# Reciprocals through DRAM, moved row sums, a reordered setup and ACT norming in a transformer layer on one core

## Chip, cores and metric

One NeuronCore of a Trainium2 chip runs one program. The metric is the device time of an execution in microseconds (us); a profile is one execution taken by the hardware profiler. Engines: PE (TensorE; PEld are its weight loads), DVE (VectorE), ACT (ScalarE), POOL (GpSimd), SP (SyncE, which here issues DMAs).

## What is computed

For x of 16 batches, 512 tokens, 128 features, in float32:

```python
x = x + layernorm(attention(layernorm(x)))   # 16 query heads, 4 key/value heads of 64, rope,
                                             # q, k, v and output projections with a rank-8 addition W + 2 B A
x = x + layernorm(experts(layernorm(x)))     # softmax router, top 8 of 64 experts (hidden 32),
                                             # plus 2 shared experts (hidden 256), silu
layernorm(x) = (x - mean) / sqrt(var + 1e-5)
```

## The kernel before

The program has four stages. **Setup** folds the rank-8 additions into the weights, splits them into a high and a low half (fp32r, a value rounded to fewer bits, and the rest; a product is then three fast products), and prepares batch 0. **Attention** handles 16 batches. A short **handover** finishes batch 15 and starts the experts. **Experts** handles the 16 batches again.

Attention: a batch `b` is a `slot` of 16 periods `r` (t = 16 b + r). A period works on one pair of heads and two of its four key tiles, so a pair takes two periods. The order is written out by hand in each engine's `slot`. PE does per period: `scores_t` (transposed scores with the row maxima subtracted, 16 products; lines 1325 to 1331), a job of `prepare` (a projection tile of the next batch, lines 1279 to 1281, in twelve of the periods), `scores` five periods ahead for the maxima (line 1302), `attend(t - 1)` (probabilities times values, line 1343), every second period `row_sums` (sums of the probabilities, line 1355), and a `turn` (transpose of a rope result, line 1286). Projections, turns and maxima share one PSUM bank, `ps_prep`: the next may begin when DVE and ACT have read the last. A projected tile goes through DVE's two rope products (lines 915 and 921, and the copy of the values to `v_sb`, line 919, between them), POOL's `rotate`, PE's turn, ACT's high half and DVE's low half (lines 931 and 935). ACT does the exponentials (line 709), DVE the maxima (line 945, 1.2 us each, two per period), POOL the additions of the probabilities before the row sums (`add_probs`, lines 612, 616 and 619, 2.4 us each, three per two periods).

The attention output of batch b-1 is finished in slot b: `inverse` takes the reciprocals of the row sums in period 1 (line 949), ACT and DVE split them (`inverse_hi`, `inverse_lo`), PE spreads them over the partitions of `ps_post` by a product with `sel` (`spread_inverse`, line 1370, two products per pair, in periods 2 to 5), DVE multiplies (`scale_out`, line 961), ACT and POOL make the halves (`out_hi`, `out_low`, periods 5 to 12), and PE projects (`project`, lines 1380 to 1382, periods 6 to 13; in batches 1 to 14 some together with the input projection, `project_halves`). Then come a norm and the residual, and the result is stored to DRAM as x1. The last slot also splits the expert weights on DVE (`split_weights`, lines 1091 and 1093) and routes batch 0.

Experts: a slot has 20 chunks of 128 hidden units (16 routed, 4 shared). PE does `down(b, c)` and `up(b, c + 7)`, three products of 512 columns each; ACT does silu (line 760) and the high half (line 770), DVE multiplies by the routing weights (line 1055), POOL makes the low half (`gate_lo`, line 634). The routing of batches b+1 and b+2 runs between them at chunks given by the table `ROUTER_AT`: statistics (DVE), rstd (POOL), norm (`norm_xe_out`, four DVE instructions of line 888), `turn_xe` (line 1428), a split (`split_x`), logits, softmax, top 8, `turn_weights` (line 1441), copies, and a trip through DRAM that lays each expert's weight on its partitions (`store_rows`, `load_wides`). The output goes through `turn_ye` (line 1477).

Of the kernel before, what the change touches and what calls it, by code (L numbers as in the profile page):

```python
# [11 lines left out]
P = 128  # L12
# [32 lines left out]
def layer_program(nc, ctx, args, x1_dram, weight_dram, out):  # L45
    (x, Wq, Wk, Wv, Wo, qA, qB, kA, kB, vA, vB, oA, oB, router_w, router_b,
     w1, b1, w2, b2, sw1, sb1, sw2, sb2, cos_t, sin_t, ident_d, sel_d, sel_m_d, one_hot_d, low_rows_d) = args
# [15 lines left out]
    ROUND_LAG = 2  # L63
    GATED, SPLITS = 5, 8
# [44 lines left out]
    wo_hi = sb("wo_hi", [P, PAIRS, D], F32R)  # L109
    wo_lo = sb("wo_lo", [P, PAIRS, D], F32R)  # L110
    o_hi = sb("o_hi", [P, 2, S], F32R)
# [4 lines left out]
    sel = sb("sel", [P, PAIRS, 2, P], F32R)  # L116
    sel_max = sb("sel_max", [P, GP, P], F32R)
    one_hot = sb("one_hot", [P, PAIRS, 32])
    low_rows = sb("low_rows", [P, 1])
# [3 lines left out]
    inv_hi = sb("inv_hi", [P, S // 2], F32R)  # L123
    inv_split = sb("inv_split", [P, S // 2], F32R)
# [9 lines left out]
    eps = sb("eps", [P, TT])  # L134

# [3 lines left out]
    def over(start, *tensors):  # L139
# [63 lines left out]
    w_raw, b_raw, wo_raw = over(  # L203
        at_probs,
        ("w_raw", [P, OCH, P], F32),
        ("b_raw", [P, OCH + 1, RANK], F32),
        ("wo_raw", [P, PAIRS * P], F32))
    w_fold, sel_raw, sel_max_raw = over(
        at_k0 + 16384,
        ("w_fold", [P, 3, 512], F32),  # L210
        ("sel_raw", [P, PAIRS, 2, P], F32),
# [5 lines left out]
    wo_fold = o_t[:, 0:2, :]  # L217
# [10 lines left out]
    ps_y = [ps_out, ps_post]  # L228

# [4 lines left out]
    w_loaded = sem("w_loaded")  # L234
    wo_loaded = sem("wo_loaded")
    set_pe = sem("set_pe")
# [25 lines left out]
    roped = sem("roped")  # L262
    rope_sum = sem("rope_sum")
# [3 lines left out]
    spread_done = sem("spread_done")  # L267
    y_turned = sem("y_turned")
    inv_done = sem("inv_done")
    inv_hi_done = sem("inv_hi_done")  # L270
    inv_lo_done = sem("inv_lo_done")
# [21 lines left out]
    norm_dve = sem("norm_dve")  # L293
# [82 lines left out]
    INV_HI = 1  # L376
    SPREAD = 2
# [14 lines left out]
    def spread_bank(pair, alone):  # L392
        return half_bank[pair % 4] if alone else ps_post[:]


    def lora_of(o):
# [6 lines left out]
    ROUTER_FIRST = {"rstd": 0, "stats": 0, "norm0": 0, "norm1": 0, "norm2": 1, "norm3": 1, "turn": 2, "split": 3,  # L403
                    "logits": 4, "shift": 4, "exp": 5, "top": 6, "match": 6, "pick": 7, "weigh": 7,
                    "turn_weights": 8, "copy": 9}
    COPIES_W = 4
    Y_COPIED, Y_TURN, Y_STATS, Y_NORM, Y_SUM = 0, 3, 5, 8, 13
    ROUTE_PE = 3
    ROUTE = 8

# [1253 lines left out]
```

## Time and profile before

| what | value |
|---|---|
| three runs | 2431.98, 2435.25 (median), 2436.52 us |
| profiled execution | 2436.09 us, span 2434.3 us |
| PE busy | 2283.1 us (94%), 13430 products |
| PEld busy | 1350.4 us (55%) |
| DVE busy | 1639.1 us (67%), 2770 instructions |
| ACT busy | 1282.1 us (53%), 1851 |
| POOL busy | 1836.5 us (75%), 1350 |
| mean granted TensorE clock | 0.980 of 2.4 GHz |
| chain that ended last | PE 72%, ACT 10%, DVE 8%, POOL 5%, issue 5% |
| setup, attention, handover, experts | about 0 to 87, 87 to 1852, 1852 to 1912, 1912 to 2434 us |

The span runs from the first to the last instruction; the execution's time has 1.8 us around it. Busy shares are means over four stages with different limits, so the rows below are taken stage by stage.

### The profile page before, as it was taken

The page shows a single profiled execution, that of the slowest core. Times are in us where ns is not written, and L with a number is a line of the kernel's source. Part 1 is how long each engine was busy: PE and PEld are TensorE (multiplying, and loading weights), DVE is VectorE, ACT ScalarE, POOL GpSimd, SP SyncE. Part 2 cuts the span into 40 slices and gives each one's busy share as a digit, 9 for nine tenths or more (in the row PEclk, how much of TensorE's full clock was granted, in tenths as well). Part 3 has the DMA queues.
Part 4 walks back from the last instruction along what each step waited for, and adds up shares of the span by engine and source line. Part 5 has one row for each costly group of instructions (what it writes and reads, how often), then busy time and mean ns, then how long its engine had stood idle before and what let it go on. Part 6 is the DMA issues. An engine that isn't in the chain of part 4 may idle for free.

```text
span 2434.3 us, 36445 instructions
## 1 busy us (share of the span) xinstructions
PE 2283.1 (94%) x13430; PEld 1350.4 (55%) x13430; DVE 1639.1 (67%) x2770; ACT 1282.1 (53%) x1851; POOL 1836.5 (75%) x1350
## 2 busy tenths in 40 slices
PE   7799999999999999999999999999997799999998
PEld 5445555555555555555555555555544677777776
DVE  3657666676757575666657576666676588888885
ACT  1244444444444444444444444444444587888876
POOL 2477877777787878787777878787766588888888
PEclk7899999999999999999999999999999899999999
DMA  2000000000000000000000000000103366666673
GB/s 59 5 1 10 1 14 5 10 14 1 14 1 14 1 14 1 14 14 1 14 1 14 1 14 1 14 1 10 45 12 96 97 176 182 151 154 159 173 178 100
DMA packets 100493, 108.70 MB, mean 45 GB/s; under 512 B 8358, under 2 KB 62676, under 8 KB 100188
## 3 DMA queue, kind: packets, MB, share of 16 engines
q1 hardware_dynamic: 98524, 105.01, 16.7%
q8 instruction: 108, 1.77, 0.3%
q10 hardware_dynamic: 1792, 1.36, 0.2%
q14 instruction: 69, 0.57, 0.1%
HBM read 89.57 MB, written 16.78 MB: 44 GB/s over the span
## 4 chain that ended last, share of the span: by engine, by line
PE 72%; ACT 10%; DVE 8%; POOL 5%; issue 5%; DVEq 0%; DMA 0%; POOLq 0%; SPq 0%; ACTq 0%
PE ps_out L1343 19%; ACT probs L709 9%; PE ps_pair L1302 6%; PE ps_pair L1325 6%; PE ps_prep L1286 4%; PE ps_pair L1331 4%; PE ps_pair L1327 4%; PE ps_pair L1329 4%; POOL gated_lo L634 3%; PE ps_sum L1355 3%; PE ps_post L1408 2%; DVE x_norm L888 2%; PE ps_prep L1308 2%; PE ps_post L1370 1%; PE ps_prep L1279 1%
## 5 line engine op out<-in xcount | busy, mean ns | idle before, releaser
L945 DVE TENSOR_REDUCE neg_max<-ps_pair 128x2 f32<-128x1024 f32 x512 | 609.0, 1219 | 262.4 <-PE ps_pair L1302 262.4
L709 ACT ACTIVATE probs<-ps_pair 128x1024 f32<-128x1024 f32 x512 | 501.8, 1026 | 214.6 <-PE ps_pair L1331 212.7
L1343 PE MATMUL ps_out<-probs,v_sb 128*64 128x512 f32 x2048 | 498.1, 607 | 0.0
L634 POOL TENSOR_TENSOR gated_lo<-gated,gated_hi 128x512 fp32r<-128x512 f32 x320 | 420.6, 1344 | 91.6 <-ACT gated_hi L770 77.3
L616 POOL TENSOR_TENSOR probs_sum<-probs_sum,probs 128x1024 f32<-128x1024 f32 x128 | 304.2, 2377 | 193.7 <-ACT probs L709 193.7
L612 POOL TENSOR_TENSOR probs_sum<-probs 128x1024 f32<-128x1024 f32 x128 | 304.4, 2378 | 162.5 <-ACT probs L709 162.5
L619 POOL TENSOR_TENSOR probs_sum<-probs_sum,probs 128x1024 f32<-128x1024 f32 x128 | 303.3, 2370 | 18.9 <-POOL probs_sum L616 0.9
L1302 PE MATMUL ps_pair<-k_pair,q_block 64*128 64x512 f32 x1024 | 221.1, 466 | 38.5 <-ACT probs L709 30.2
L1343 PEld LDWEIGHTS ps_out<-probs,v_sb 128*64 128x64 f32 x2048 | 124.8, 136 | 221.8 <-issue 221.6
L719 ACT ACTIVATE o_t<-ps_out 128x512 f32<-128x512 f32 x128 | 76.4, 597 | 313.2 <-PE ps_out L1343 313.2
L1325 PE MATMUL ps_pair<-q_block,k_pair 64*128 64x512 f32 x1024 | 230.7, 447 | 8.3 <-DVE neg_max L945 8.3
L1331 PE MATMUL ps_pair<-max_rows,sel_max 64*128 64x512 f32 x1024 | 203.9, 394 | 0.0
L1327 PE MATMUL ps_pair<-q_block,k_pair 64*128 64x512 f32 x1024 | 203.4, 393 | 0.0
L1329 PE MATMUL ps_pair<-q_block,k_pair 64*128 64x512 f32 x1024 | 202.7, 392 | 0.0
L770 ACT ACTIVATE gated_hi<-gated 128x512 fp32r<-128x512 f32 x320 | 200.4, 627 | 0.1
L1302 PEld LDWEIGHTS ps_pair<-k_pair,q_block 64*128 64x128 f32 x1024 | 96.0, 185 | 159.0 <-ACT probs L709 70.7
L760 ACT ACTIVATE ps_pair<-ps_pair,bias_cols 128x512 f32<-128x512 f32 x208 | 137.4, 661 | 77.1 <-PE ps_pair L1456 76.1
L626 POOL TENSOR_TENSOR o_lo<-o_t,o_hi 128x512 fp32r<-128x512 f32 x128 | 165.3, 1292 | 8.3 <-ACT o_hi L730 8.1
L696 ACT ACTIVATE q_block<-ps_prep 128x512 fp32r<-128x512 f32 x120 | 71.8, 599 | 182.8 <-PE ps_prep L1286 182.8
L915 DVE TENSOR_TENSOR rope_c<-ps_prep,cos_sb 128x256 f32<-128x256 f32 (+1 forms) x180 | 107.7, 598 | 77.0 <-PE ps_prep L1281 65.3
L961 DVE TENSOR_TENSOR o_t<-o_t,ps_post 128x512 f32<-128x512 f32 x120 | 82.4, 686 | 108.5 <-PE ps_post L1370 108.5
L1055 DVE TENSOR_TENSOR gated<-ps_pair,wide_rest 128x512 f32<-128x512 f32 x144 | 96.5, 678 | 81.5 <-ACT ps_pair L760 81.5
(215 smaller groups left out, 4609.0 us busy)
## 6 DMA issues: line engine op xcount, KB each, us to landing
wide_rest<-routing_weights SPq DMA_DIRECT2D x192, 256.0 KB, 6.8
wide_first<-routing_weights SPq DMA_DIRECT2D x64, 256.0 KB, 3.9
routing_weights<-weight_rows SPq DMA_DIRECT2D x16, 512.0 KB, 4.2
x_in<-in_L_attn_x_dram SPq DMA_DIRECT2D x16, 256.0 KB, 3.3
x_again<-in_L_attn_x_dram SPq DMA_DIRECT2D x16, 256.0 KB, 3.5
x_after_attention<-y_t SPq DMA_DIRECT2D x16, 256.0 KB, 2.4
x_in<-x_after_attention SPq DMA_DIRECT2D x16, 256.0 KB, 9.1
xe_again<-x_after_attention SPq DMA_DIRECT2D x16, 256.0 KB, 9.3
```

The costliest lines, as they stand in the source:

```text
L612: nc.gpsimd.tensor_tensor(total, probs[:, at, :, :], probs[:, at + 1, :, :], ALU.add).then_inc(add_done, 1)
L616: nc.gpsimd.tensor_tensor(total, total, probs[:, at, :, :], ALU.add).then_inc(half_added, 1)
L619: nc.gpsimd.tensor_tensor(total, total, probs[:, at + 1, :, :], ALU.add).then_inc(add_done, 1)
L634: nc.gpsimd.tensor_tensor(gated_lo[:, g % SPLITS, :], gated[:, g % GATED, :], gated_hi[:, g % SPLITS, :].bitcast(F32), ALU.subtract).then_ ...
L709: nc.scalar.activation(probs[:, s % 4, :, :], ps_pair[s % 2][:], ACT.Exp).then_inc(exp_done, 1)
L945: nc.vector.reduce_max(neg_max[:, group % 2, qt, pair % GP:P:HD], ps_pair[i][:], AX_X, negate=True).then_inc(max_done, 1)
L1302: last = mm(ps_pair[i][:, j, :], q[rows, qt * P:(qt + 1) * P], k[rows, pair // GP, 0, :], start=True, stop=True)
L1325: mm(ps_pair[i][:, j, :], k[rows, 0, :], q_hi[rows, :], start=True, stop=False)
L1327: mm(ps_pair[i][:, j, :], k[rows, 0, :], q_lo[rows, :], start=False, stop=False)
L1329: mm(ps_pair[i][:, j, :], k[rows, 1, :], q_hi[rows, :], start=False, stop=False)
L1331: last = mm(ps_pair[i][:, j, :], sel_max[rows, pair % GP, :], max_rows[rows, t // 4 % 2, :], start=False, stop=True)
L1343: last = mm(ps_out[HD * j:HD * j + HD, :], v_sb[b % 2][:, kt, kv * HD:(kv + 1) * HD], probs[:, s % 4, j, :], start=(kt == 0), stop=(kt == ...
```

## The change

Its parts, in the order of the program:

- Setup: the weights are transposed by `turn`, the rank-8 parts are made by four wide products (512, 512, 256 and 256 columns), ACT copies them into `w_fold` and DVE adds the transposed weights (`fold`). Keys and values (n = 2) go first. The output weights' fold moves into periods 1 to 5 of batch 0 (`prepare_wo`).
- Reciprocals: no split, no `sel`. SP stores them to DRAM (`store_inverse`, four DMAs, each value eight times) and loads them back, spread over the partitions, per pair of heads (`load_inverse`, 256 KB, a ring of four). DVE's `scale_out` reads them in SBUF, one per period, in periods 4 to 11, behind the maxima. SP does this after `load_x` and before `load_x_again` and `store_x1`.
- Every second `row_sums` (t % 4 == 3) stands between `scores_t` and the preparation, instead of at the end of the period before.
- The copy of the values stands behind the first maximum (`copy_values`).
- POOL's `out_low` stands between the two additions of an odd period.
- Handover: the first four `up` and their activations stand ahead of the last projections; the first rows of routing weights are stored before the last slot ends.
- Experts: DVE computes `xe_shift = -mean * rstd`, ACT norms with it as bias; the router's stages and `turn_ye` move by up to two chunks.

```diff
-    def spread_at(r, side):
-        pair = 2 * (r - SPREAD) + (side == 4)
-        return pair if 0 <= pair < PAIRS else None
...
-    ROUTER_AT = {"rstd": -15, "stats": -14, "norm0": -11, "norm1": -10, "norm2": -9, "norm3": -8, "turn": -6, "split": -5,
+    ROUTER_AT = {"rstd": -15, "stats": -14, "bias": -11, "norm": -11, "turn": -5, "split": -5,
                  "logits": -3, "shift": -2, "exp": -1, "top": 1, "match": 2, "pick": 2, "weigh": 3,
-                 "turn_weights": 5, "copy": 5}
+                 "turn_weights": 7, "copy": 7}
...
-    Y_COPIED, Y_TURN, Y_STATS, Y_NORM, Y_SUM = 0, 3, 5, 8, 13
+    Y_COPIED, Y_TURN, Y_STATS, Y_NORM, Y_SUM = 0, 4, 5, 8, 13
...
-    A_STATS, A_NORM, A_TURN, A_LOGITS, A_SHIFT, A_PICK, A_TURN_W = 10, 11, 12, 12, 13, 14, 15
+    A_STATS, A_NORM, A_TURN, A_LOGITS, A_SHIFT, A_PICK, A_TURN_W = 9, 10, 12, 12, 13, 13, 14
...
+        def store_inverse(a):
+            sp.wait_ge(inv_done, a + 1)
+            for k in range(4):
+                rows = inv_sum[32 * k:32 * k + PAIRS, :].unsqueeze(1).to_broadcast([PAIRS, COPIES, S // 2])
+                sp.dma_start(inverse_dram[a, :, k // 2, :, (k % 2) * (S // 2):(k % 2 + 1) * (S // 2)], rows).then_inc(inv_stored, 16)
+
+        def load_inverse(a, pair):
+            n = a * PAIRS + pair
+            if pair == 0:
+                sp.wait_ge(inv_stored, 4 * 16 * (a + 1))
+            if n >= INV_RING:
+                sp.wait_ge(scaled, n - INV_RING + 1)
+            source = inverse_dram[a, pair].rearrange("j c s -> (j c) s").unsqueeze(1).to_broadcast([2 * COPIES, HD // COPIES, S])
+            sp.dma_start(inv_wide[:, n % INV_RING, :], source).then_inc(inv_loaded[pair], 16)
...
+        def norm_xe_out(c):
+            act.wait_ge(xe_shifted, c.nth(1, 1))
+            if c.has(ROUTE_PE, 1 - ROUTE_PE):
+                act.wait_ge(prep_pe2, c.nth(ROUTE_PE, 1 - ROUTE_PE))
+            for t in range(TT):
+                last = nc.scalar.activation(x_norm[:, t, :], x_in[:, t, :], ACT.Identity, bias=xe_shift[:, t:t + 1], scale=rstd[:, 2, t:t + 1])
+            last.then_inc(norm_act, 1)
...
-        def scale_out(a, pair, alone=False):
+        def scale_out(a, pair):
             n = a * PAIRS + pair
-            dve.wait_ge(spread_done, n + 1)
+            dve.wait_ge(inv_loaded[pair], 16 * (a + 1))
             dve.wait_ge(o_copied, n + 1)
-            nc.vector.tensor_tensor(o_t[:, n % O_RING, :], o_t[:, n % O_RING, :], spread_bank(pair, alone), ALU.mult).then_inc(scaled, 1)
+            nc.vector.tensor_tensor(o_t[:, n % O_RING, :], o_t[:, n % O_RING, :], inv_wide[:, n % INV_RING, :], ALU.mult).then_inc(scaled, 1)
...
+                elif kind == "proj":
+                    copy_values(c, n)
                 if t + AHEAD < ALL:
                     maxima(2 * (t + AHEAD) + 1)
-                if b > 0 and r == INV_HI:
-                    inverse_lo(b - 1)
+                if b > 0 and SCALE <= r < SCALE + PAIRS:
+                    scale_out(b - 1, r - SCALE)
...
-                if b > 0 and spread_at(r, 1) is not None:
-                    spread_inverse(b - 1, spread_at(r, 1))
                 if b == NB - 1:
                     ahead(r, 1)
+                if t % 4 == 3:
+                    row_sums(t // 2 - 1)
...
-                if t % 2 == 0 and t > 0:
+                if t % 4 == 0 and t > 0:
                     row_sums(t // 2 - 1)
                 prepare(t, 3)
+                if b == 0:
+                    prepare_wo(r)
...
+        for n in FOLD_ORDER:
+            if n == 2:
+                mm(ps_sum[:, 0:256], lora_a[:, 1, :], o_flat[:, 8 * P:10 * P], start=True, stop=True)
+                last = mm(ps_sum[:, 256:512], lora_a[:, 2, :], o_flat[:, 10 * P:12 * P], start=True, stop=True)
+            else:
+                last = mm(rank_bank[n], lora_a[:, 0, :], o_flat[:, 4 * n * P:(4 * n + 4) * P], start=True, stop=True)
+            last.then_inc(set_pe, 1)
```

## Rows read from the trace of the kernel before

**Rows 1.** By stretch: length, busy PE, PEld, DVE, ACT, POOL, clock, DMA, GB/s.

```profile
194.00:1745.00 1551.00, 1512.74 (x9738) 806.05 (x9738) 1014.59 (x1457) 736.23 (x989) 1202.46 (x838) 1.00 0.03 7
...
1912.00:2434.00 522.00, 475.96 (x2165) 378.96 (x2163) 406.29 (x963) 408.73 (x666) 436.00 (x364) 0.99 0.63 159
```

**Rows 2.** Timeline of PE, attention batch 8; start, us taken, line, count, idle before.

```profile
969.02 0.50 PE L1325 MATMUL ps_pair<-q_block,k_pair 64*128 64x512 f32 x2
...
976.62 0.50 PE L1325 MATMUL ps_pair<-q_block,k_pair 64*128 64x512 f32 x2 [0.48 <-DVE neg_max L945]
...
982.95 0.50 PE L1325 MATMUL ps_pair<-q_block,k_pair 64*128 64x512 f32 x2
...
990.08 0.50 PE L1325 MATMUL ps_pair<-q_block,k_pair 64*128 64x512 f32 x2
...
1003.40 0.50 PE L1370 MATMUL ps_post<-inv_split,sel 128*128 128x256 f32 x2
1003.83 0.49 PE L1325 MATMUL ps_pair<-q_block,k_pair 64*128 64x512 f32 x2
...
1005.89 0.51 PE L1370 MATMUL ps_post<-inv_split,sel 128*128 128x256 f32 x2
1006.24 0.39 PE L1279 MATMUL ps_prep<-wqkv_hi,xt_hi 128*128 128x512 f32 x1
...
1079.89 0.50 PE L1325 MATMUL ps_pair<-q_block,k_pair 64*128 64x512 f32 x2
```

**Rows 3.** Who waited for whom, whole execution; total us, times, longest.

```profile
PE ps_pair L1302 <- ACT probs L709: 30.2, 112, 0.4
...
PE ps_prep L1441 <- DVE weight_split L1031: 29.1, 15, 7.0
...
PE ps_prep L1428 <- DVE x_norm L888: 19.0, 15, 7.7
```

**Rows 4.** Timeline of PE in the setup.

```profile
14.67 0.49 PE L1568 MATMUL ps_pair<-ident,w_raw 128*128 128x128 f32 x2 [1.79 <-ACT o_t L838]
...
33.01 0.80 PE L1279 MATMUL ps_pair<-wqkv_hi,xt_hi 128*128 128x512 f32 x1 [1.93 <-DVE wqkv_lo L1195]
...
44.60 0.90 PE L1286 MATMUL ps_pair<-ident,rope_s 128*128 128x128 f32 x3
...
71.92 0.80 PE L1302 MATMUL ps_pair<-k_pair,q_block 64*128 64x512 f32 x2 [1.41 <-DVE q_block L931]
```

**Rows 5.** Timeline of DVE at the start of attention batch 8.

```profile
974.67 0.42 DVE L919 COPY v_sb<-ps_prep 128x256 f32<-128x256 f32 x1 [2.17 <-PE ps_out L1343]
```

**Rows 6.** Timeline of DVE and POOL in the last attention batch.

```profile
1776.01 0.69 DVE L1093 TENSOR_TENSOR w_lo<-w_sb,w_hi 128x512 fp32r<-128x512 f32 x1
...
1784.12 1.65 DVE L1093 TENSOR_TENSOR w_lo<-w_sb,w_hi 128x512 fp32r<-128x512 f32 x1
...
1783.76 1.46 POOL L626 TENSOR_TENSOR o_lo<-o_t,o_hi 128x512 fp32r<-128x512 f32 x1
```

**Rows 7.** DMA issues of the page; count, KB, median us to landing.

```profile
wide_first<-routing_weights SPq DMA_DIRECT2D x64, 256.0 KB, 3.9
```

**Rows 8.** Timeline of DVE and PE between attention and experts.

```profile
1852.67 1.76 DVE L949 RECIPROCAL inv_sum<-ps_sum 128x256 f32<-128x256 f32 x1 [0.59 <-PE ps_sum L1355]
...
1858.83 0.77 PE L1380 MATMUL ps_post<-o_hi,wo_hi 128*128 128x512 f32 x1 [2.05 <-POOL o_lo L626]
...
1891.17 1.11 PE L1428 MATMUL ps_prep<-ident,x_norm 128*128 128x128 f32 x4 [7.70 <-DVE x_norm L888]
```

**Rows 9.** Groups by shape; busy us, mean ns, idle before and its end.

```profile
L634 POOL TENSOR_TENSOR gated_lo<-gated,gated_hi 128x512 fp32r<-128x512 f32 x320 | 420.6, 1344 | 91.6 <-ACT gated_hi L770 77.3 <-PE ps_out L1472 12.4
...
L1477 PE MATMUL ps_post<-ident,ye_t 128*128 128x128 f32 x32 | 5.3, 287 | 4.0 <-DVE ye_t L1061 4.0
...
L1477 PE MATMUL ps_out<-ident,ye_t 128*128 128x128 f32 x32 | 5.2, 285 | 3.2 <-DVE ye_t L1061 3.2
```

**Rows 10.** Timeline of DVE in the middle of the expert stage.

```profile
2220.53 4.89 DVE L888 TENSOR_SCALAR x_norm<-x_in,mean_var,rstd 128x128 f32<-128x128 f32 x4
```

More of the change, by code:

```diff
@@ L545, in slot @@
                 load_experts()
+            if not first:
+                inverses(b.const - 1)
+            if not left:
                 load_first_x1()
@@ L548, in slot @@
                 load_x_again(b.plus(-1))
+            if not left:
+                store_first_rows()
+            if not first:
                 store_x1(b.plus(-1))
@@ L645, in slot @@
                     rstd_of(2, Batch(0), norm_stat, norm_rstd, norm_chain, 1)
-                add_probs(t)
-                if b > 0 and O_SPLIT <= r < O_SPLIT + PAIRS:
-                    out_low(b - 1, r - O_SPLIT)
+                low = (b - 1, r - O_SPLIT) if b > 0 and O_SPLIT <= r < O_SPLIT + PAIRS else None
+                add_probs(t, between=low)
+                if low and t % 2 == 0:
+                    out_low(*low)
                 kind, c, n = job_at(t, 1)
@@ L859, in _ @@
         y_norm(NB - 2)
-        inverse_hi(NB - 1)
         copy_out(NB * PAIRS - 1)
+        act.wait_ge(set_act2, 1)
+        act.wait_ge(set_dve2, 1)
+        for c in range(EARLY):
+            activate(Batch(0), c)
         for pair in range(PAIRS):
@@ L1415, in project_halves, with prepare_wo @@
                 last_out.then_inc(half_projected, 1)
+        def prepare_wo(r):
+            if WO_RANK <= r < WO_RANK + 2:
+                half = r - WO_RANK
+                if half:
+                    pe.wait_ge(wo_dve, half)
+                mm(ps_post[:], lora_b[:, OCH, :], oa_raw[:, half * 512:half * 512 + 512], start=True, stop=True).then_inc(wo_pe, 1)
+            if WO_TURN <= r < WO_TURN + 2:
+                half = r - WO_TURN
+                pe.wait_ge(wo_dve, half + 2)
+                for o in range(4):
+                    last = turn(ps_post[:, o * P:(o + 1) * P], wo_sum[:, half, o * P:(o + 1) * P], ident[:])
+                last.then_inc(wo_pe, 1)
         def turn_y(a):
@@ L1572, in _ @@
-        pe.wait_ge(set_dve, 7)
-        for job in first_jobs[1:]:
-            if job == ("turn", 0):
-                pe.wait_ge(wo_loaded, 16)
-                for o in range(PAIRS):
-                    out = (ps_out, ps_post)[o // 4][:, o % 4 * P:(o % 4 + 1) * P]
-                    mm(out, wo_raw[:, o * P:(o + 1) * P], ident[:], start=True, stop=False)
-                    last = mm(out, oa_raw[:, o * P:(o + 1) * P], lora_b[:, OCH, :], start=False, stop=True)
-                last.then_inc(set_pe, 1)
+        pe.wait_ge(b_loaded, 4 * 16)
@@ L1630, in tiled @@
         return np.ascontiguousarray(a.astype(np.float32).reshape(seq // P, P, HALF).transpose(1, 0, 2))
[L1631 to L1637 removed]
+    pairs = NQ // 2
     sel_max = np.zeros((P, pairs // NKV, P), np.float32)
```

373 lines of the change are left out of this document (202 added, 171 removed).

## The prediction, made before the change was run

> **What bounds the kernel now.** I read the busy times by stretch first, since this program is three programs in a row (attention for 16 batches, a handover, experts for 16 batches) and an average over them says little. In attention TensorE is busy 1512.7 of 1551 us at a granted clock of 1.00 (its upper level, 2.4 GHz); POOL is busy 78%, DVE 65%, ACT 47% [rows 1]. What leaves TensorE's queue there is gained in full, as long as nobody else gets late. The timeline of TensorE shows a rigid pattern: the scores of batch 8 begin at 969.02, those of batch 9 at 1079.89, so 110.87 us for a batch of 16 periods [rows 2]. In the expert stage TensorE is busy 476 of 522 us, POOL 436, ACT 409, DVE 406 [rows 1]: four engines within 15%, so a gain on one soon meets the next. The list of waits then names TensorE's holes [rows 3]. The setup is a chain through all engines and is read from TensorE's timeline [rows 4].
>
> **The change part by part.**
>
> Setup. TensorE starts the weight fold at 14.67; the first projection comes at 33.01; the output weights' fold then holds the first turn until 44.60, and the first scores stand at 71.92 [rows 4]. After the change the 24 products of 128 columns and their 24 of rank 8 become 12 transposes and four wide products, and DVE adds the two. So half of the passes that fill the 18.3 us from 14.67 to 33.01 go, and the transposes can run while ACT still scales the rank factors; I take 12 us off (9 is half, 15 if nothing but the wide products were left). The output fold (first projection done about 35, turn at 44.60) goes into four periods of batch 0; of its 9 us I count 7, since the turn must also wait for DVE and POOL. Against it, four weight splits and the statistics of batch 1 move into the DVE-bound loop behind: +3. And batch 0 now carries two products of 512 columns in two passes and eight transposes, +3, less a batch's share of the waits below, which gives about 4 back. **Net -17**, between -8 and -22.
>
> Spreading the reciprocals. Two products of line 1370 leave TensorE eight times per batch. What one pair occupies is read from starts: 1003.40 to 1003.83 and 1005.89 to 1006.24, 0.43 and 0.35 us [rows 2], 0.39 on average: 8 x 0.39 = 3.1 us per batch.
>
> Value copies. In period 0 DVE's copy to v_sb stands between the two rope products and waits 2.17 us for the last attend of the old batch [rows 5], with the maxima behind it. Period 0 takes 7.60 us (969.02 to 976.62); period 2, the same work plus two spreads, takes 7.13 (982.95 to 990.08), so 6.35 without them [rows 2]. The copy now stands behind the first maximum: 1.25 us per batch.
>
> Row sums. TensorE waits 30.2 us, 112 times, with line 1302 for ACT's exponentials [rows 3], seven times per batch, where no projection stands between. Every second group of row sums moves just there: 30.2/16 = 1.9 us per batch, less some 0.7 for more changes of tile shape around them: 1.2.
>
> Together 5.55 us per batch if nothing else gets late. **What is new and can be late** is the scaling. It read the factor from PSUM; now both inputs are in SBUF, and POOL adds all the time. The rows have the nearest case, the subtraction of line 1093 with two SBUF inputs: 0.69 us at 1776.01, but 1.65 at 1784.12, ending just after POOL's 1.46 us instruction from 1783.76 [rows 6]. The DVE instruction stands until POOL's is over. The Trainium skill says the same in "SBUF — State Buffer", in its rules on the port pair that DVE and GpSimd share: a tensor_tensor whose inputs are both in SBUF shuts POOL's reads out or is shut out, for a whole instruction. A price of 0.69 for each scaling would follow only if that rule did not hold. So a scaling costs from 0.69 to about 3 us; I take 1.7. It stands after both maxima, thus delays first the low half of the next turn, which frees the single ps_prep bank for the next projection. That is tight where a turn ends a period whose DVE work was late: periods 5 and 9, where the pair would be ready some 1 us after TensorE wants it; at 7 and 11 DVE has no rope work and is free earlier. So +2.0 per batch, between 0 and 4. **Net -3.55 per batch, 14 batches: -50**, between -22 and -78. ACT's copy and DVE's split of the reciprocals go too; they were off the path.
>
> The DMAs that replace the spread: four stores and eight loads of 256 KB per batch on SP's queue. The same broadcast load lands in 3.9 us [rows 7]; reciprocals are ready in period 1, scaling starts at the end of period 4, three periods or some 20 us later, so stores and loads (about 8 us) are covered. If that cover went, DVE would stop in front of the maxima. x_again and x1 queue behind the last loads until period 8 and are wanted a batch later. POOL's reordered out_low adds 1.3 us ahead of every second sum; the probabilities' ring has a period in hand: 0.
>
> Last attention batch. Spreads and waits go as above, but DVE has weight splits, scalings and maxima, all but the maxima open to POOL. I set **0**, between -8 and +8.
>
> Handover. Now: reciprocal at 1852.67, first projection at 1858.83 [rows 8]. New: reciprocal done at 1854.4, store and load each up to 3.9 us [rows 7], then scaling (0.69), ACT's copy and POOL's low half (up to 1.46 [rows 6]), some 2.3: 1864.5, 5.5 later. Four expert products run meanwhile, which gives back 3, but they then wait for POOL's low halves, which come after the projections. The transpose of batch 1 that waits 7.70 us [rows 8] comes one chunk (some 1.5 us: 481 us over about 16 x 20 chunks) later and hangs on the same POOL queue. **+4.5**, between -2 and +12.
>
> Experts. TensorE waits 29.1 us for weight_split, 7.0 of it once in the handover, and 19.0 for x_norm, 7.7 of it the one in the handover [rows 3]; before the output transposes it waits 3.2 + 4.0 [rows 9]. That leaves 22.1 + 11.3 + 7.2 = 40.6 us. Turning the weights two chunks later (3 us, against waits of 22.1/14 = 1.6) takes the first; ACT norming without POOL's interference takes the second (four DVE passes took 4.89 us at 2220.53 [rows 10]); one chunk more takes the third. Costs: the split of x now has two chunks, not three, between transpose and logits, about 0.3 per batch, 4; the wide loads of the next batch start as much later, before a use some five chunks off, with a store of 512 KB and a first load between: just in time, 0. POOL, busy 436 of 522 us, would be busy 436 of 481, and it too must make good what it waits for ACT (77.3 us before its low halves [rows 9]), so I leave 6 of the gain to POOL. ACT's norming waits for DVE's shift with the activations of the next chunks queued behind it; TensorE works seven chunks after them, so a wait of one chunk costs 0. **-31**, between -8 and -41.
>
> Sum: -17 - 50 + 0 + 4.5 - 31 = -93.5 against the profiled execution's 2436.1 (span 2434.3): 2342.6, rounded 2342. That execution is 0.8 above the median of the runs, which I let stand in the range.
>
> **The rivals.**
>
> B, the port costs TensorE nothing: DVE is only 65% busy in attention and its delays die out in the slack. 14 x 2.0 = 28 more: 2314. Against it: the bank is single. 0.17.
>
> C, POOL becomes the bound of the experts: 84% busy now, and it idles mainly for ACT, whose table loads and new norms stay. The gain there falls from 31 to 8: 2365. 0.17.
>
> D, the last batch and the handover cost their upper bounds, because the reciprocals' round trip through DRAM is bare there: 8 + 7.5 more: 2358. 0.11.
>
> E, slower: each of eight scalings per batch stands a whole POOL addition (2.4 us) and the maxima behind it are late every time. At 1.7 us of TensorE per scaling: 15 x 13.6 = 204 on top of the gains without stall, 2342 - 28 + 204 = 2518. It decides from about 120/(15 x 8) = 1 us per scaling. The standing itself is seen [rows 6]; against the price speaks that only two to four of eight scalings have a bank behind them. 0.03.
>
> F, the change does not do what it says: ACT's norming waits for DVE's shift, which needs POOL's rstd, so the hole before the transpose only moves. Gain less 11: 2353, inside the forecast's range. It shares the forecast's chance.
>
> **How the numbers follow.** Forecast 0.52, B 0.17, C 0.17, D 0.11, E 0.03. The range reaches to B's and the setup's good ends (2342 - 28 - 5 - 10 = 2299) and to C with a further batch-wise loss (2365 + 25 = 2390): 2298 to 2390. A change of 0.2% (4.9 us) is about what a measurement of this kernel can tell. Only E ends on the other side, and I take 0.01 each from the rest for no change and for trouble not named: faster 0.95, same 0.01, slower 0.04.
>
> **What would show it.** Right: the first scores near 55; batch starts 107.3 us apart; period 0 near 6.4; waits of line 1302 for ACT near zero; a new wait of the projection for q_block or k_pair after periods 5 and 9; scalings with a mean of 1.3 us or more; expert batches 2 us shorter, waits for weight_split and x_norm gone outside the handover. Wrong: batches at 110 us or more, scalings of 0.69 throughout, or POOL's low halves ahead of TensorE's holes in every expert batch.

## The result, and the profile after

| | before | after |
|---|---|---|
| median of 4 runs each | 2434.54 us | 2404.77 us |
| ratio, 95% interval | | 0.9878 (0.9861 to 0.9895) |
| profiled execution, its span | 2436.09, 2434.3 | 2404.53, 2402.7 |

The change saves 29.8 us; 93.5 was forecast, and the range ended at 2390. So the first reading is by stage, from the same marks in TensorE's timeline of both kernels: the scores that open a batch, the last row sums, the first product of an expert batch.

| stage | before | after | difference | forecast |
|---|---|---|---|---|
| to the scores that open batch 1 | 193.0 | 170.3 | -22.7 | -17 |
| attention batches 1 to 14 | 1551.5 | 1514.0 | -37.5 | -50 |
| last attention batch, to its row sums | 108.1 | 110.5 | +2.4 | 0 |
| to the first product of the second expert batch | 68.1 | 74.1 | +6.0 | +4.5 |
| the experts behind it | 513.6 | 533.8 | +20.2 | -31 |

The sum is -31.6, as the spans have it. The middle three stages came out inside their bounds and the setup 0.7 past its better one. The experts came out on the other side: 35.33 us for a batch instead of 33.64.

The attention stretch and the last 522 us, by stretch, with the columns of [rows 1]:

```profile
170.00:1684.00 1514.00, 1470.30 (x9520) 779.64 (x9518) 1078.59 (x1443) 725.83 (x976) 1242.11 (x838) 1.00 0.11 30
1880.00:2402.00 522.00, 469.79 (x2084) 371.81 (x2082) 350.70 (x908) 407.31 (x697) 423.46 (x355) 0.97 0.60 152
```

In the experts DVE does 55 us less than in [rows 1], and nobody does more for it: every engine is less busy in the same 522 us. Work left, time did not; so somebody waits. The waits of the whole execution name him (us in total, times, longest):

```profile
ACT x_norm L791 <- DVE xe_shift L1044: 72.2, 16, 7.8
PE ps_pair L1383 <- ACT probs L749: 19.6, 82, 0.4
PE ps_prep L1477 <- DVE k_pair L986: 17.8, 14, 1.3
PE ps_prep L1518 <- DVE xe_lo L1049: 11.5, 9, 1.6
PE ps_post L1552 <- ACT gated_hi L818: 10.3, 7, 1.5
PE ps_out L1555 <- POOL gated_lo L673: 9.7, 13, 3.1
PE ps_out L1552 <- ACT gated_hi L818: 8.8, 6, 1.5
```

Against [rows 3]: the waits for weight_split are off the list; those for ACT's exponentials fell from 30.2 to 19.6, not to near zero. New are ACT standing 72.2 us for the shift, TensorE's down products waiting for the high halves that ACT makes, and the projection waiting for k_pair, as forecast. One expert batch, timelines of ACT, DVE, POOL and PE:

```profile
2113.23 1.65 ACT L791 ACTIVATE x_norm<-x_in,xe_shift,rstd 128x128 f32<-128x128 f32 x4 [4.47 <-DVE xe_shift L1044]
2114.78 0.67 ACT L808 ACTIVATE gated<-ps_pair,bias_cols 128x512 f32<-128x512 f32 x1
...
2109.31 0.69 DVE L1104 TENSOR_TENSOR weight_t<-ps_prep,weight_t 64x512 fp32r<-64x512 f32 x1
2110.03 0.69 DVE L1112 TENSOR_TENSOR gated<-ps_pair,wide_rest 128x512 f32<-128x512 f32 x1
2110.64 1.35 DVE L935 TENSOR_SCALAR out_sb<-ps_out,mean_var,rstd 128x128 f32<-128x128 f32 x4
2111.92 1.27 DVE L1044 SCALAR_TENSOR_TENSOR xe_shift<-mean_var,rstd 128x4 f32<-128x4 f32 x1
...
2110.64 2.53 POOL L673 TENSOR_TENSOR gated_lo<-gated,gated_hi 128x512 fp32r<-128x512 f32 x2
...
2116.02 0.50 PE L1552 MATMUL ps_post<-gated_hi,w_hi 128*128 128x512 f32 x1 [1.46 <-ACT gated_hi L818]
2117.38 0.50 PE L1555 MATMUL ps_post<-gated_lo,w_hi 128*128 128x512 f32 x1 [0.63 <-POOL gated_lo L673]
2123.39 1.07 PE L1518 MATMUL ps_prep<-router_sb,xe_t 128*128 128x64 f32 x8 [1.62 <-DVE xe_lo L1049]
```

Read it from ACT. ACT comes to the norms at 2108.75 and stands 4.47 us for `xe_shift`. In that time DVE finishes its weight copies, weighs a chunk, norms the output rows and only then makes the shift. The shift has 4 columns and takes 1.27 us; POOL's pair of instructions ends at 2113.17, just before the shift does (2113.19). Behind ACT's norms stand the activations and high halves of the next chunks. TensorE still has work until 2114.56, then stands, and goes on at 2116.02 when ACT has made one more high half.

The setup and the handover, timelines of PE and DVE:

```profile
18.27 0.47 PE L1360 MATMUL ps_pair<-wqkv_hi,xt_hi 128*128 128x512 f32 x1 [1.25 <-DVE wqkv_lo L1262]
...
49.67 0.50 PE L1383 MATMUL ps_pair<-k_pair,q_block 64*128 64x512 f32 x2 [1.41 <-DVE q_block L982]
...
1794.89 1.76 DVE L1002 RECIPROCAL inv_sum<-ps_sum 128x256 f32<-128x256 f32 x1 [0.99 <-PE ps_sum L1436]
...
1805.77 0.69 DVE L1008 TENSOR_TENSOR o_t<-o_t,inv_wide 128x512 f32<-128x512 f32 x1 [3.15 <-DMA inv_wide<-inverse_sums]
...
1809.02 0.77 PE L1447 MATMUL ps_post<-o_hi,wo_hi 128*128 128x512 f32 x1 [7.82 <-POOL o_lo L646]
```

The first projection comes at 18.27 instead of 33.01 and the first scores at 49.67 instead of 71.92 [rows 4]. In the handover the reciprocals need 9.1 us from their end (1796.65) to the first scaling. TensorE's granted clock differs in both stretches too. In the setup it was 0.54 and 0.61 before (15 to 30 and 30 to 45 us) and is 0.77 and 1.00 after. In the handover it was 0.81 before (1853 to 1871) and is 0.57 after (1801 to 1824).

### The profile page after: what moved, and what is told of

Same layout as the page of the kernel before. It is cut to its first block, busy times and chain, and to the rows that moved or that the text cites. A ratio compares the mean times of both kernels' runs of the same rounds, so it can differ in the third digit from the quotient of the medians.

```text
span 2402.7 us, 36076 instructions
## 1 busy us (share of the span) xinstructions
PE 2230.2 (93%) x13126; PEld 1313.3 (55%) x13126; DVE 1656.4 (69%) x2714; ACT 1286.4 (54%) x1899; POOL 1879.1 (78%) x1350
## 3 DMA queue, kind: packets, MB, share of 16 engines
q10 hardware_dynamic: 1792, 1.36, 0.2%
## 4 chain that ended last, share of the span: by engine, by line
PE 60%; DVE 11%; POOL 9%; ACT 9%; issue 9%; DMA 1%; SPq 0%; DVEq 0%; POOLq 0%; ACTq 0%
PE ps_out L1424 17%; POOL gated_lo L673 8%; ACT probs L749 8%; PE ps_pair L1383 6%; PE ps_pair L1406 5%; PE ps_prep L1367 4%; PE ps_pair L1412 3%; PE ps_pair L1408 3%; PE ps_pair L1410 3%; DVE neg_max L996 3%; DVE o_t L1008 3%; PE ps_sum L1436 2%; PE ps_post L1478 2%; PE ps_prep L1360 2%; PE ps_prep L1389 2%
## 5 line engine op out<-in xcount | busy, mean ns | idle before, releaser
L661 POOL TENSOR_TENSOR probs_sum<-probs_sum,probs 128x1024 f32<-128x1024 f32 x128 | 304.5, 2379 | 142.1 <-ACT probs L749 142.1
L666 POOL TENSOR_TENSOR probs_sum<-probs_sum,probs 128x1024 f32<-128x1024 f32 x128 | 319.2, 2494 | 9.8
L1383 PE MATMUL ps_pair<-k_pair,q_block 64*128 64x512 f32 x1024 | 214.9, 463 | 26.8 <-ACT probs L749 19.6
L818 ACT ACTIVATE gated_hi<-gated 128x512 fp32r<-128x512 f32 x320 | 201.2, 630 | 14.7 <-DVE gated L1112 14.2
L1383 PEld LDWEIGHTS ps_pair<-k_pair,q_block 64*128 64x128 f32 x1024 | 95.7, 185 | 144.8 <-issue 74.2
L1008 DVE TENSOR_TENSOR o_t<-o_t,inv_wide 128x512 f32<-128x512 f32 x128 | 170.1, 1330 | 6.8 <-DMA inv_wide<-inverse_sums 6.8
```

The lines of the kernel that those rows point to most:

```text
L661: nc.gpsimd.tensor_tensor(total, total, probs[:, at, :, :], ALU.add).then_inc(half_added, 1)
L666: nc.gpsimd.tensor_tensor(total, total, probs[:, at + 1, :, :], ALU.add).then_inc(add_done, 1)
L1383: last = mm(ps_pair[i][:, j, :], q[rows, qt * P:(qt + 1) * P], k[rows, pair // GP, 0, :], start=True, stop=True)
```

## The experiments

Each edit is to the changed kernel unless said. "Batch" is the mean length of attention batches 2 to 13 or of expert batches 2 to 14, from TensorE's timeline of the profiled execution. A time without an interval is that of a single execution.

**Who delays the experts.** Two edits take ACT's wait away: ACT norms three chunks later, or DVE norms in four passes again.

```diff
-"bias": -11, "norm": -11, "turn": -5,
+"bias": -11, "norm": -8, "turn": -5,
```

> The changed kernel with the ACT norms of the router rows three chunks later. Theory A (ACT stands in front of the norms for DVE's shift, and the activations queued behind it starve TensorE): the wait of x_norm for xe_shift falls from 72 us to under 15, an expert batch falls from 35.4 us to 32.0-33.2, the time from 2404.8 to about 2370 (2362-2380). Theory B (POOL's low halves bound the expert batches): the batch stays above 35.0 and the time within 5 us of 2404.8. Theory C (the moved turn of the weights and of x costs the 1.8 us per batch, not ACT's wait): the batch stays at 34.5-35.4.

Measured: 2390.01 us (ratio 0.9825, 0.9808 to 0.9841), batch 34.07. The waits:

```profile
PE ps_prep L1518 <- DVE xe_lo L1049: 24.5, 15, 2.1
ACT x_norm L791 <- DVE xe_shift L1044: 11.1, 2, 7.8
```

The wait for the shift is gone except in the handover and the time falls by 14.8 us: ACT's wait is a cause. But theory A wanted a batch of 33.2 or less. The mean hides two kinds of batches: six of the thirteen take 32.5 to 33.6 us, the other seven 34.8 or 34.9. TensorE stands 1.8 us before the logits in all of them; in the seven longer ones, and in no other, its granted clock then falls to 0.5 (1.2 GHz, the lower level) for 3.4 us. TensorE's timeline in one of these:

```profile
2112.68 1.35 PE L1518 MATMUL ps_prep<-router_sb,xe_t 128*128 128x64 f32 x8 [1.78 <-DVE xe_lo L1049]
...
2115.21 0.63 PE L1537 MATMUL ps_pair<-xe_hi,w_hi 128*128 128x512 f32 x1
2115.64 0.63 PE L1538 MATMUL ps_pair<-xe_lo,w_hi 128*128 128x512 f32 x1
...
2117.31 0.40 PE L1537 MATMUL ps_pair<-xe_hi,w_hi 128*128 128x512 f32 x1
2117.55 0.39 PE L1538 MATMUL ps_pair<-xe_lo,w_hi 128*128 128x512 f32 x1
```

A product of 512 columns starts 0.43 us after the last one there, and 0.23 us after it once the clock is back. In the changed kernel the clock falls in seven of thirteen batches too, but costs nothing visible: twelve of them take 35.4 us with it or without it.

```diff
-"bias": -11, "norm": -11, "turn": -5,
+"norm0": -11, "norm1": -10, "norm2": -9, "norm3": -8, "turn": -5,
```

> The changed kernel with the router rows normalised by four DVE passes again, at the chunks where the kernel before had them; every other stage as moved by the change. Theory A: the batch falls below the 33.64 us of the kernel before, to 32.2-33.4, since the later turns then bring what they were meant to; time 2365-2378. Theory C: the batch is 34.5-35.4, time above 2392.

Measured: 2377.81 us (0.9768, 0.9754 to 0.9783), batch 33.19. So norming on ACT, as it was placed, cost 27.0 us; theory A is right in this one. The stretch 1900 to 2300 of the two runs, norms on ACT three chunks later and norms on DVE:

```profile
1900.00:2300.00 400.00, 370.98 (x1662) 297.76 (x1661) 276.63 (x728) 331.05 (x565) 334.13 (x280) 0.97 0.65 165
1900.00:2300.00 400.00, 371.21 (x1710) 297.63 (x1709) 335.04 (x794) 325.10 (x531) 344.28 (x290) 1.00 0.66 166
```

In that stretch TensorE stands before the turn of the router rows and the logits for 22.8 us in either run. With the norms on DVE the time is split into two waits (about 1.1 and 0.8 us per batch), and the clock stays at its upper level in all thirteen batches. So with ACT's wait gone, what is left between the two is mainly the clock: 7 x 1.5 = 10.5 us of 13 x 0.88 = 11.4.

The moved turns brought only 0.45 us per batch. The steps of TensorE from chunk to chunk show why. The turn of the weights gained 1.8 us and the output's turn 0.7. The turn of the router rows and the logits lost 1.2 (2.48 us over the plain chunks before, 3.72 here). Another 0.7 is lost at chunk 12 (2.07 us instead of 1.36), where TensorE now waits 0.5 us for POOL's low half. Over all the runs this step (at chunk 11 or 12) is there when the wait for weight_split is gone, and absent when that wait is back (weights turned at 5 or 6, or logits a chunk later): TensorE meets one or the other.

```diff
-"turn_weights": 7, "copy": 7}
+"turn_weights": 5, "copy": 5}
```

> The changed kernel with the turn of the routing weights and DVE's copies of them back at chunk 5. DVE's three copies (2.0 us) then no longer stand right ahead of the shift. Theory A with this as a part of it: the longest-standing wait of ACT for the shift falls from 4.4 to about 2.5 us per batch, the wait for weight_split comes back (1.6 us), so the batch is 34.3-35.2 us and the time 2390-2402. If the copies play no part in it: 35.4 + 1.6 = 37 us and 2427.

Measured: 2419.02 us, batch 36.23. ACT's wait fell from 4.4 to 1.9 us, so the copies do stand in front of the shift; but the wait for weight_split came back at 2.3 us, more than the 1.6 assumed. Between the two expectations, and a loss. Again the mean mixes two kinds: four batches take 34.6 to 35.2 us, as theory A had it and less than the changed kernel's 35.4. The other nine take 35.6 to 37.5, and in each the clock falls to 0.5 for 3.4 us or twice that, in most of them behind the wait for weight_split.

```diff
-"norm": -11, "turn": -5,
+"norm": -11, "turn": -6,
```

> The changed kernel with the turn of the router rows back at six chunks ahead instead of five, norms still on ACT. If the 2.0 us that TensorE stands before the logits (for xe_t and xe_lo) come from the later turn, they fall to under 1 and the batch to 34.2-34.6 us, unless the turn itself then waits for x_norm; if they come from ACT's backlog behind the norms, the batch stays within 0.3 of 35.4.

Measured: 2410.62 us, batch 35.86: the mean is outside both. Nine of the thirteen batches take 35.4 or 35.5 us, though, as in the changed kernel and in the second expectation; three take 37.0 to 38.6, each with a fall of the clock (the last one takes 34.7, as it takes 34.6 there). The wait before the logits grew to 18.8 us in 400 us (8.5 in the changed kernel), and the turn now waits for x_norm too.

**What attention's terms are worth.** First the scaling.

```diff
-nc.vector.tensor_tensor(o_t[:, n % O_RING, :], o_t[:, n % O_RING, :], inv_wide[:, n % INV_RING, :], ALU.mult)
+nc.vector.tensor_tensor(o_t[:, n % O_RING, 0:8], o_t[:, n % O_RING, 0:8], inv_wide[:, n % INV_RING, 0:8], ALU.mult)
```

> The changed kernel with DVE's scaling of each pair cut to 8 of 512 columns, so that most of the rows go on unscaled; all waits and transfers stay. Theory A (the new stall of 1.9 us per batch before the projections of periods 6, 7 and 11 is the scaling standing on POOL's additions): the waits of TensorE for k_pair and q_block are gone, an attention batch falls from 108.2 to 106.1-106.5 us. Theory B (the stall comes from the moved row sums or from POOL's order): the batch stays above 107.5.

Measured: batch 107.31, neither. Only 0.87 us went. The timelines of DVE and POOL say why:

```profile
960.41 1.83 DVE L1008 TENSOR_TENSOR o_t<-o_t,inv_wide 128x8 f32<-128x8 f32 x1
962.16 0.68 DVE L986 TENSOR_TENSOR k_pair<-ps_prep,k_pair 128x512 fp32r<-128x512 f32 x1
...
959.83 2.38 POOL L666 TENSOR_TENSOR probs_sum<-probs_sum,probs 128x1024 f32<-128x1024 f32 x1
```

A scaling of 8 columns takes 1.83 us, because it stands until POOL's addition ends at 962.21. Its own work is not the price; the standing is. The changed kernel has the same picture at full width, with TensorE behind it:

```profile
966.00 2.35 DVE L1008 TENSOR_TENSOR o_t<-o_t,inv_wide 128x512 f32<-128x512 f32 x1
968.27 0.68 DVE L986 TENSOR_TENSOR k_pair<-ps_prep,k_pair 128x512 fp32r<-128x512 f32 x1
...
965.41 2.40 POOL L666 TENSOR_TENSOR probs_sum<-probs_sum,probs 128x1024 f32<-128x1024 f32 x1
...
969.01 0.50 PE L1477 MATMUL ps_prep<-wqkv_hi,xt_hi 64*128 64x512 f32 x1 [1.27 <-DVE k_pair L986]
```

The Trainium skill states this in "SBUF — State Buffer", section "Who interferes with whom": a DVE instruction with two SBUF inputs and a GpSimd one that reads SBUF exclude each other for a whole instruction. The trace agrees, 1.83 us for 8 columns.

Then the order: the low half of the keys needs nothing of the scaling, so it can go first.

```diff
                 kind, c, n = job_at(t - 1, 3)
                 if kind == "turn":
                     stack_lo(c, n)
...
+                if b > 0 and SCALE < r <= SCALE + PAIRS:
+                    scale_out(b - 1, r - SCALE - 1)
...
-                if b > 0 and SCALE <= r < SCALE + PAIRS:
-                    scale_out(b - 1, r - SCALE)
```

> The changed kernel with each scaling moved behind DVE's low half of the turned keys or queries (start of the next period) instead of ahead of it; all work is done. Theory A: only the order matters, since DVE has time: batch 106.1-106.8 us, waits for k_pair and q_block under 0.3 us per batch, 14 batches give 20-29 us, time 2376-2385. Theory B (the port makes DVE late wherever the scaling stands): the stall moves to another wait, batch above 107.7.

Measured: 2381.51 us (0.9784, 0.9768 to 0.98), batch 106.70, as theory A had it. Timeline of DVE:

```profile
955.98 0.69 DVE L986 TENSOR_TENSOR k_pair<-ps_prep,k_pair 128x512 fp32r<-128x512 f32 x1 [0.26 <-ACT k_pair L741]
956.58 1.41 DVE L1008 TENSOR_TENSOR o_t<-o_t,inv_wide 128x512 f32<-128x512 f32 x1
```

The scaling still stands (1.41 us), but the low half that TensorE waits for is ahead of it. The stall cost 108.18 - 106.70 = 1.48 us per batch. The mean scaling fell from 1330 to 1102 ns with the move, still well over the 686 of the kernel before.

```diff
-                if t % 4 == 3:
-                    row_sums(t // 2 - 1)
...
-                if t % 4 == 0 and t > 0:
+                if t % 2 == 0 and t > 0:
                     row_sums(t // 2 - 1)
```

> The changed kernel with the row sums all behind the attend again, none between scores and projection. As forecast: 1.2 us per batch dearer, 109.4. By the trace (TensorE's waits for ACT's exponentials fell only from 25.4 to 16.0 us in 14 batches, 0.7 each): 108.4-109.0. If the moved sums hide nothing: 108.2.

Measured: 2427.58 us, batch 109.59. The moved row sums are worth 1.41 us; my reading of the trace (0.2 to 0.8) was too low. By periods: leaving periods 2, 6, 10 and 14 they free 0.57 us in each; in periods 3 and 15, where no projection stands, they cost nothing, in 7 and 11 they cost 0.5 and 0.4. The hole they fill in 3 and 15 is thus a whole group of sums wide, more than the listed wait of PE for ACT.

```diff
-                elif kind == "proj":
-                    copy_values(c, n)
...
                     rope_products(c, n)
+                    copy_values(c, n)
```

> The changed kernel with DVE's copy of the values back behind the rope products and ahead of the maxima. As forecast 1.25 us per batch, all of it in period 0 (6.74 to 7.6-8.0 us): batch 109.2-109.5 us. If the gain of period 0 came from the row sums instead: period 0 stays under 7.0.

Measured: 2420.65 us, batch 108.97, period 0 at 7.26 (6.73 in the changed kernel) and period 1 at 6.34 (6.12). Behind the rope products the copy costs 0.79 us, less than expected. This edit does not restore the old order, though: in the kernel before the copy stood between the two rope products, and period 0 took 7.60. No run separates the 0.33 us between.

What is left: 110.86 - 106.70 = 4.16 us without the stall, less 1.41 and 0.79, is 1.96. Of it, 0.33 is that rest of period 0. Periods 2 to 5, where the spreads stood, give the spreads 1.6: together they took 27.41 us before and 25.79 with the row sums back in their old place. I tested the spreads in the kernel before.

```diff
-    last = mm(bank[:, half * (S // 2):(half + 1) * (S // 2)], sel[:, pair, half, :], inv_split[:], start=True, stop=True)
+    last = mm(bank[:, half * (S // 2):half * (S // 2) + 16], sel[:, pair, half, :], inv_split[:, 0:16], start=True, stop=True)
```

> The kernel before with each of the two products that spread a pair's reciprocals cut to 16 of 256 columns (most of the scaled rows are then not what they were). If a spread costs TensorE what its starts show, 0.39 us per pair: batch 110.9 to about 108.0. If it fills holes that TensorE has anyway (1.95 us per batch by difference of the other runs), 109.0-109.4; the narrow products still cost something, so a little above that.

Measured: batch 110.42. Narrowing gives 0.44 us in all, and the waits for ACT's exponentials rose from 21.7 to 23.8 us over the same twelve batches. Periods 2 to 5 are 0.10 to 0.13 shorter each. Less than either expectation: two products of 16 columns with their weight loads still stand there, and the run does not say what they cost. It neither confirms nor refutes 1.6; 3.1 is not supported.

**Both corrections, and further places for the router.**

> The changed kernel with both corrections: each scaling behind the stacking, the router rows normalised by DVE. If the two causes are independent (attention 23.3 us, experts 27.0 us by the runs that had one alone): 2404.8 - 23.3 - 27.0 = 2354.5 us, attention batch 106.7, expert batch 33.2. If they share a resource: above 2360.

Measured: 2357.07 us (0.9682, 0.9667 to 0.9696), batches 106.73 and 33.17. The two causes add, to within 2.6 us. This beats both kernels.

```diff
-"rstd": -15, "stats": -14, "norm0": -11, "norm1": -10, "norm2": -9, "norm3": -8, "turn": -5,
+"rstd": -17, "stats": -16, "norm0": -13, "norm1": -12, "norm2": -11, "norm3": -10, "turn": -6,
```

> As the kernel with both corrections, and the statistics, POOL's rstd and the four norms of the router rows two chunks earlier, the turn back at six chunks ahead. Theory A (the router rows come late because their norms stand behind DVE's weight copies at chunk 7): the waits for x_norm and before the logits fall from 1.8 + 1.9 us per batch to 0.3 + 1.2, batch 31.0-31.8, time 2325-2336. If other work of POOL or DVE is the limit: batch above 32.5.

Measured: 2362.17 us (0.9705, 0.9689 to 0.9721), batch 33.23, theory A refused: TensorE still waits 1.1 us for x_norm. DVE's timeline there has no hole over 0.1 us from 2102.0, where an activation of ACT releases it, to the output norms at 2117.1.

```diff
-"logits": -3, "shift": -2, "exp": -1, "top": 1, "match": 2, "pick": 2, "weigh": 3,
+"logits": -2, "shift": -1, "exp": 0, "top": 2, "match": 3, "pick": 3, "weigh": 4,
```

> As the kernel with both corrections, with the logits, their shift, the exponentials and the choice of experts one chunk later, so that three chunks lie between turn and logits again. Forecast's term (one chunk fewer costs 0.3 us) right: batch 32.9. By the runs since (1.93 us before the logits against 1.18 in the kernel before): 32.2-32.7, time 2342-2350; if the later exponentials and weights cost something in turn, 33.0 or more.

Measured: 2355.64 us in its one run, batch 32.83, near the 32.9 of the forecast's term: 0.34 better, and a wait of 1.4 us for weight_split is back. With the turn and copies of the weights at 8 as well:

> As the kernel with both corrections and logits one chunk later, with the turn and the copies of the routing weights also one chunk later (8), behind the weighing that moved. If only TensorE's wait for weight_split (1.4 us per batch there) stood against that kernel: batch 32.8 to 31.4, time 2333-2340. If the weighted rows then reach the next batch late (their store and loads start a chunk later) or DVE's unbroken run of work from the exponentials to the norms is the limit: the wait reappears in front of DVE's weighing or of the turn of the router rows, batch 32.3-33.2, time 2348-2360.

Measured: 2363.06 us (0.9699, 0.9683 to 0.9716), batch 33.64. The wait for weight_split went; DVE now waits for the loads of the weighted rows (7.4 us, 10 times, in 350 us) and TensorE for x_norm and xe_lo. The waits are where the second expectation put them; batch and time are above its ranges.

```diff
-    EARLY = 4
+    EARLY = 2
```

> The kernel with both corrections with two expert products ahead of the last output projections instead of four. The forecast let the four give back 3 us of the handover, 0.75 each: then from the end of attention to the first product of the second expert batch it takes 74.9 + 1.5 = 76.4 us. If they give nothing back because TensorE stands for the reciprocals' way through DRAM anyway and their followers wait for POOL: 74.5-75.3.

Measured, on the kernel with both corrections: 74.2 us against 74.8. Two of the four early products give nothing back; the other two were not tested.

```diff
-    last = nc.scalar.activation(x_norm[:, t, :], x_in[:, t, :], ACT.Identity, bias=xe_shift[:, t:t + 1], scale=rstd[:, 2, t:t + 1])
+    last = nc.scalar.activation(x_norm[:, t, 0:8], x_in[:, t, 0:8], ACT.Identity, bias=xe_shift[:, t:t + 1], scale=rstd[:, 2, t:t + 1])
```

> The changed kernel with ACT's norms three chunks later, and each norm cut to 8 of 128 columns (most of the router rows are then stale). If ACT's own time for the four norms (1.6 us per batch) is what keeps that kernel at 34.07 us where DVE's norms give 33.19: batch 32.6-33.3. If the late turn does, whoever norms: 33.8-34.1.

Measured, with the norms three chunks later: batch 34.59, dearer than at full width (34.07). The clock falls in ten of the thirteen batches here and in seven there. The three others take 32.8 to 33.3 us, against 32.5 to 33.6 at full width, so ACT's own time for the norms is not seen in them. The mean is outside both expectations. A wait that had hardly shown before drew the attention (us in total, times, longest):

```profile
DVE gated L1112 <- DMA wide_first<-routing_weights: 37.0, 12, 4.5
```

That made a new theory: the loads of the weighted rows, which the later turn of the weights delays, are the bound. Three edits, all with the scalings moved, start them a chunk earlier.

```diff
-"bias": -11, "norm": -11, "turn": -5,
+"bias": -11, "norm": -8, "turn": -5,
...
-"turn_weights": 7, "copy": 7}
+"turn_weights": 6, "copy": 6}
```

> The changed kernel with each scaling behind the stacking, ACT's norms three chunks later, and the turn and copies of the routing weights at chunk 6 instead of 7 (5 before the change). Theory D (with ACT's wait gone, the 3.4 us for which DVE waits in front of the next batch's first weighing is the next bound, and its end is set by the weights' store and first load, which the change put two chunks later): the batch falls from 34.07 to 32.7-33.3 us, time 2349-2357 (2390.0 less 23.3 for the scaling, less 10 to 18). Theory E (the late loads are only just in time and cost nothing): the batch stays at 34.0 or rises by a wait for weight_split, time 2366 or more.

Measured: 2372.88 us, batch 34.24: theory E. DVE still stands 3.4 us per batch before that weighing, as it does with the loads a chunk later, so the loads do not set that wait. The five batches in which the clock stays up take 33.2 or 33.3 us, as there; chunk 12 is back at 1.36 us, and a wait for weight_split (0.9 us) takes its place.

> As that kernel, but with the whole chain of the router, from the statistics to the turn of the weights, one chunk earlier instead of only its last step, ACT's norms at nine chunks ahead. Theory D: the loads are a chunk earlier and no wait for weight_split comes back: batch 32.2-32.9, time 2342-2351. Theory E: 34 us and 2366, since moving all stages alike changes nothing but the loads.

Its stages from statistics to copies are each one less than there. Measured: 2372.81 us (0.9741, 0.9724 to 0.9757), batch 34.53, and 33.6 in the seven batches without a fall of the clock: worse.

> The kernel with both corrections (norms on DVE), with the whole chain of the router one chunk earlier. If its batch of 33.2 us is set by DVE's unbroken run of work between the exponentials and the norms, the place in the order is nearly indifferent: 33.0-33.4, time 2354-2360. If the late loads set it: 31.8-32.4, time 2337-2346.

Measured: 2373.06 us, batch 34.29, where 33.17 stood: outside both, worse, and here the clock falls in only two of the thirteen batches. TensorE now waits 2.3 us for x_norm. The theory of the loads falls.

## Why the prediction was wrong, point by point

- **Setup**: right in kind, 5.7 us too small, just past its better bound. To the first projection 14.7 us were saved, the 15 that I had named as the case in which nothing but the wide products were left, not 12. From there to the first scores 7.5 went (38.9 to 31.4), where 7 - 3 = 4 were forecast. How much of this is fewer passes and how much the higher granted clock (0.77 and 1.00 where it was 0.54 and 0.61) no run separates; the forecast took the old passes at their old clock.
- **Spreads** (3.1 per batch): 1.6 by periods 2 to 5, half of the forecast. I priced a product by the distance of starts in a single period.
- **Value copy** (1.25): 0.79 by the run, up to 1.12 if the rest of period 0 is its old place between the rope products. **Row sums** (1.2): 1.41. The mechanisms were right, and period 0 fell to 6.73, not 6.4. No row stood behind the 0.7 that I took off for changes of tile shape, and no run shows it.
- **Scaling** (2.0 of stall): 1.48, in the predicted place, behind DVE's stand for POOL. Mean of a scaling 1330 ns (1.7 assumed, 1.3 named as the mark). In all 1.96 + 0.79 + 1.41 - 1.48 = 2.68 us per batch, where the 1.96 is a difference and not a measurement, against 3.55 forecast. I had called the stall a price of the port; the run that moved the scaling shows it to be one of order as well.
- **Last batch and handover**: +2.4 and +6.0, inside the bounds. The way through DRAM took 9.1 us where the bounds had 7.8, and the 3 us that the early products were to give back are not to be seen. Behind that hole TensorE's clock stood at 0.5 from 1804.8 to 1825.2, against 6.9 us from 1855.8 before; the forecast had no term for it.
- **Experts** (-31, came +20.2): this step failed, 51 of the 62 us. As I put it: "TensorE works seven chunks after them, so a wait of one chunk costs 0", and again in the rival in which "the hole before the transpose only moves". Both halves were wrong. The wait is not one chunk but 4.5 us, more than three plain chunks of 1.36, with 1.65 us of norms behind it. And TensorE's down products need ACT's high halves, which in the program stand five chunks ahead, not seven (`LEAD` less `ROUND_LAG`). In time the lead was 5.8 us: ACT stopped at 2108.75 and TensorE at 2114.56. ACT was away for 6.1 us and then had an activation and a high half to make. The mechanism was named and priced at nothing; it cost 2.1 us per batch (35.33 against 33.19), 27.0 us in all by the run with DVE's norms.
- **The moved turns**, the other 24 us: they gained 0.45 instead of 2.2 per batch. I had said of the split of x that "two chunks, not three, between transpose and logits" cost "about 0.3 per batch"; turn and logits lost 1.2 with DVE norming. And with the wait for weight_split gone, TensorE stands for POOL's low half at chunk 12: 0.7 per batch, some 10 us, where I had left 6 to POOL.
- **Rivals**: C had the place right (experts) and the cause wrong; POOL is less busy after the change than before, and the most it took is the 0.7 above. One mark of being wrong did come: POOL's low halves end a wait of TensorE in every expert batch, at chunks 12 and 14 (0.5 and 0.6 us). B fell: the port does cost TensorE time. D's bounds were not reached. E's mechanism, the stall, is real at 1.48 us per batch, not 13.6. F named the wait that decided, but took 11 us off the gain for it and expected no loss.

What stays open: with ACT's wait gone, eight arrangements of the router gave batches of 32.8 to 34.5 us. Where ACT norms, the falls of the clock account for much of the spread: nearly all batches without one took 33.2 to 33.6 us. All stages a chunk earlier with DVE norming took 34.1 without them, and that was not taken apart. Late loads do not account for it: three kernels that started them a chunk earlier got no better. DVE's unbroken work before the norms is seen where DVE norms, but no run lightened it alone. Nor was it tested whether splitting TensorE's one wait before the logits in two would keep the clock up where ACT norms.

## What to carry to other kernels

Price a wait by everything queued behind the waiting instruction and by how far that engine really runs ahead, read from the timeline; the distance in the order of the program is not a lead in time. When an operation must stand for another engine, ask first what is queued behind it: moving 8 scalings per batch behind work that did not need them gave 23.3 us, though they still took 1102 ns on average, 686 before the change. And before moving an operation from a busy engine to a less busy one, look whether the new one has to ask the old one for an operand. Last, when a mean is worse than the waits explain, look at the single rounds and at the clock in each.

## What the hardware showed that was not expected

- A DVE instruction with both inputs in SBUF can stand until POOL's running one ends even when it is small: 1.83 us for 8 columns; the shift of 4 columns took 1.11 us on average over 16.
- A small store and load through DRAM (64 KB stores, 256 KB load) took 9.1 us from the end of the reciprocal to the first use, though the median load landed 3.4 us after its issue.
- With ACT's norms three chunks later, the granted clock fell to 0.5 (1.2 GHz) for 3.4 us in seven of thirteen expert batches, each time after TensorE had stood 1.8 us before the logits, and these batches took 1.5 us longer. With the norms on DVE, where TensorE stood 1.1 and 0.8 us apart, it did not fall once in thirteen.
